# A transformer step on one core: the up projection with its last rows in pairs, and another order of work on ScalarE

**Profile.** The page is one execution under the profiler, slowest core; times in us unless marked ns, Lnnn a source line. Parts: engine busy times, 40 slices in busy tenths (PEclk is TensorE's granted clock), DMA queues, the critical chain, the costliest instruction groups (busy, mean ns, idle before and its releaser), DMA issues. The chain is left out here.

```text
span 600.9 us, 16690 instructions
## 1 busy us (share of the span) xinstructions
PE 568.3 (95%) x6399; PEld 499.6 (83%) x6399; DVE 378.8 (63%) x926; ACT 350.3 (58%) x731; POOL 176.1 (29%) x237
## 2 busy tenths in 40 slices
PE   5889999999999999999999999888988999998997
PEld 5668888888898898898898898778877888887886
DVE  6846876786686776776677777745437436446431
ACT  1335755755756647647647557535785665674841
POOL 5722443443443344344334434501000000000000
PEclk9989999999999999999999999999997999998999
DMA  6960010001102002202002100000000000000000
GB/s 103 263 139 1 2 16 15 0 15 54 52 3 27 0 10 59 52 0 30 0 10 59 39 13 1 1 3 3 4 2 1 3 4 19 2 4 17 3 14 21
DMA packets 36054, 16.00 MB, mean 27 GB/s; under 512 B 24975, under 2 KB 35173, under 8 KB 36010
## 3 DMA queue, kind: packets, MB, share of 16 engines
q1 hardware_dynamic: 35626, 14.59, 10.8%
q0 software_dynamic: 384, 0.79, 0.7%
HBM read 14.37 MB, written 1.01 MB: 26 GB/s over the span
## 5 line engine op out<-in xcount | busy, mean ns | idle before, releaser
L423 POOL TENSOR_TENSOR ps<-ps,mx 128x512 f32<-128x512 f32 x96 | 100.0, 1042 | 173.8 <-DVE mx L869 173.8
L866 DVE TENSOR_TENSOR ps<-banks_s,mask 128x512 f32<-128x512 f32 x96 | 65.5, 682 | 43.2 <-PE banks_s L1322 43.2
L1394 PE MATMUL banks_m<-h1T,w 97*128 97x256 f32 (+1 forms) x384 | 91.4, 379 | 0.9 <-DVE h1T L944 0.8
L561 ACT ACTIVATE pT<-banks_s 128x512 f32<-128x512 f32 x96 | 54.0, 596 | 47.5 <-PE banks_s L1331 47.5
L1394 PEld LDWEIGHTS banks_m<-h1T,w 97*128 97x128 f32 (+1 forms) x384 | 70.0, 189 | 10.3 <-DVE h1T L944 1.0
L652 ACT ACTIVATE ps<-banks_s,jmx 82x164 f32<-82x164 f32 x192 | 58.1, 396 | 33.9 <-DVE jmx L1054 33.9
L555 ACT ACTIVATE ps<-ps 128x512 f32<-128x512 f32 x96 | 60.0, 627 | 21.5 <-POOL ps L423 21.5
L1404 PE MATMUL banks_m<-w,f 128*128 128x192 f32 x384 | 68.9, 330 | 0.0
L869 DVE TENSOR_REDUCE mx<-ps 128x4 f32<-128x512 f32 x96 | 65.9, 686 | 3.3
L1404 PEld LDWEIGHTS banks_m<-w,f 128*128 128x128 f32 x384 | 61.6, 190 | 4.7 <-issue 4.6
L1054 DVE TENSOR_REDUCE jmx<-banks_s 82x3 f32<-82x492 f32 x64 | 38.4, 659 | 33.0 <-PE banks_s L1520 33.0
(11 more groups left out here) (217 smaller groups left out, 1021.4 us busy)
## 6 DMA issues: line engine op xcount, KB each, us to landing
w<-in_w SPq DMA_DIRECT2D x8, 576.0 KB, 4.1
ln<-in_ln SPq DMA_DIRECT2D x8, 192.0 KB, 3.0
jw<-in_jw SPq DMA_DIRECT2D x2, 576.0 KB
hid<-in_patches SPq DMA_DIRECT2D x1, 864.0 KB
out<-jout SPq DMA_DIRECT2D x8, 96.0 KB
wqk<-in_wqkv SPq DMA_DIRECT2D x8, 72.0 KB
wv<-in_wqkv SPq DMA_DIRECT2D x4, 144.0 KB
hid<-in_conv_w SPq DMA_DIRECT2D x1, 576.0 KB
```

Source lines behind the costliest of these rows:

```text
L423: g.tensor_tensor(ps[i][:], ps[i][:], m, ALU.subtract).then_inc(s_centred, 1)
L561: a.activation(pT[i][:].rearrange("p r t -> p (r t)"), turned_bank(i), ACT.Copy).then_inc(s_pT, 1)
L866: v.tensor_tensor(ps[i][:].rearrange("p (u j) t -> p u j t", u=2), score_bank(i).rearrange("p (u j t) -> p u j t", u=2, j=2), m, ALU.add). ...
L1394: i = t.matmul(up_at(y, c)[:, q * 2 * T:(q + 1) * 2 * T], w1[0:kdim(k), k, m * 128:(m + 1) * 128], h1T[0:kdim(k), k, :], start=(k == 0), s ...
```

**Old kernel.**

| | before |
|---|---|
| median of 3 runs | 610.55 us (602.11 to 616.09) |
| the profiled execution's own time | 602.78 us |
| its span in the trace | 600.9 us |
| granted TensorE clock, mean | 0.986 of full speed |
| TensorE matmul busy | 568.3 us (95%) |
| VectorE busy | 378.8 us (63%) |
| ScalarE busy | 350.3 us (58%) |
| GpSimd busy | 176.1 us (29%) |
| up projection, all 384 matmul records | 91.4 us |
| GELU of the text steps, 48 operations | 28.6 us |

**Reference program.**

```python
h = layer_norm(h + a @ Wo[l] + bo[l], ln1_s[l], ln1_b[l])        # a: band attention, 12 heads
f = gelu(h @ W1[l] + b1[l])                                      # up: 192 -> 768
h = layer_norm(h + f @ W2[l] + b2[l], ln2_s[l], ln2_b[l])        # down: 768 -> 192
...
h = concat([image, text], axis=1)                                # 8 x 164 x 192
h = h + attention(layernorm(h))                                  # the joint stage
h = h + ffn(layernorm(h))
```

**Change tried.** The 192 inputs of the up projection are split into 128 and 64 rows. The 64 last rows of even units lie on partitions 0 to 63 and those of odd units on partitions 64 to 127, and `h1` carries its last 64 columns twice so that `h1T` has them on both halves. The bias leaves the product and is given to GELU, which becomes six operations of 256 columns. The copies `hT` and `h1T` go from VectorE to ScalarE, and ScalarE's order around the GELUs changes. The last text step has a form of its own, without pairs, ahead of the joint stage's second scores. `w1` is loaded by five transfers in place of two, and for the next layer once the last GELU, not the last product, is done. These loads are left out here. The parts below are ScalarE's, then VectorE's (from `dve`), then TensorE's (from `pe.wait_ge(s_gelu[0], y)`).

```diff
+        def up_at(y, m):
+            if alone(y):
+                return TXT[(3, 1, 2)[m // 2]][:, m % 2 * 2 * T:m % 2 * 2 * T + 2 * T]
+            at = (0, 2) if m >= 4 else (3, 1)
+            lo = (0, 2 * T)[m in (2, 3, 5)]
+            return TXT[at[m % 2]][:, lo:lo + 2 * T]
+
+        def gelu_of(y, c):
+            return ((0, 1), (2, 3), (4, 5))[c] if alone(y) else ((0, 2), (1, 3), (4, 5))[c]
...
+            def hT_copy(s, first):
+                act.wait_ge(s_hT_ps, s + 1)
+                if not first:
+                    act.wait_ge(s_v_ps, s)
+                a.activation(hT[0:KD, :, :], TXT[2][0:KD, :].rearrange("p (k t) -> p k t", k=KT), ACT.Copy).then_inc(s_hT, 1)
+
+            def h1T_copy(y, first):
+                act.wait_ge(s_h1T_ps, y + 1)
+                if not first:
+                    act.wait_ge(s_up[1], y)
+                a.activation(h1T[:], TXT[1].rearrange("p (k t) -> p k t", k=2), ACT.Copy).then_inc(s_h1T, 1)
...
             def gelu(y, c, first=False):
-                act.wait_ge(s_up[c], y + 1)
+                act.wait_ge(s_up[c // 2], y + 1 + (alone(y) and c == 1))
                 if c == 0 and not first:
                     act.wait_ge(s_down, y)
-                a.activation(f[:, 2 * c:2 * c + 2, :], up_at(y, c).rearrange("p (c t) -> p c t", c=2), ACT.Gelu).then_inc(s_gelu[c], 1)
+                for m in gelu_of(y, c):
+                    i = a.activation(f[:, m, :], up_at(y, m), ACT.Gelu, bias=b1[:, m:m + 1])
+                i.then_inc(s_gelu[c], 1)
...
+                if not last:
+                    hT_copy(s + 1, False)
                 prob_T(s, 2, first)
                 prob_T(s, 3, first)
+                if not first:
+                    h1T_copy(s - 1, second)
...
+                prob(s, 4)
                 if not last:
                     first_queries_and_keys(s + 1, False)
-                prob(s, 4)
+                prob(s, 5)
+                if not first:
+                    a.activation(table[:, 1:2], ones_row[0:1, 0:1], ACT.Gelu)
                 if not last:
                     last_queries(s + 1, False)
-                prob(s, 5)
+                prob_T(s, 4, first)
+                prob_T(s, 5, first)
                 if not first:
                     gelu(s - 1, 0, second)
-                prob_T(s, 4, first)
-                if not first:
                     gelu(s - 1, 1)
-                prob_T(s, 5, first)
-                if not first:
                     gelu(s - 1, 2)
-                    a.activation(table[:], ones_row[0:1, 0:1], ACT.Exp)
+                    a.activation(table[:, 0:1], ones_row[0:1, 0:1], ACT.Exp)
...
+            for c in range(3):
+                gelu(STEPS - 1, c)
+            a.activation(table[:, 0:1], ones_row[0:1, 0:1], ACT.Exp)
+            j_queries_and_values(1, 1, 4)
             j_prob(0, 4, 5, 6, 7)
-            j_prob_T(0, 4, 5)
-            j_queries_and_values(1, 1, 4)
-            j_prob_T(0, 6, 7)
             j_keys(1, 0, 4)
+            j_prob_T(0, 4, 5, 6, 7)
...
-            for c in range(3):
-                gelu(STEPS - 1, c)
-            a.activation(table[:], ones_row[0:1, 0:1], ACT.Exp)
...
-                divided_and_shifted(0, y, ln1, lambda u: h1[:, u, :], s_h1)
+                dve.wait_ge(s_scl[0], y + 1)
+                dve.wait_ge(s_rs[0], y + 1)
+                for lo, hi, at in ((0, D, 0), (128, D, D)):
+                    for u in range(2):
+                        i = v.scalar_tensor_tensor(h1[:, u, at:at + hi - lo], n1[:, u, lo:hi], rs[0][:, u:u + 1], ln1[:, 1, lo:hi], ALU.mult, ALU.add)
+                i.then_inc(s_h1, 1)
...
-                if not last:
-                    hT_copy(s + 1, False)
-                if not first:
-                    h1T_copy(s - 1, second)
...
                     pe.wait_ge(s_gelu[0], y)
+                    pe.wait_ge(s_gelu[2], y)
...
-                transposed(h1, TXT[1], T, s_h1T_ps)
+                for k in range(2):
+                    for u in range(2):
+                        i = t.transpose(TXT[1][:, (2 * k + u) * T:(2 * k + u + 1) * T], h1[:, u, k * 128:(k + 1) * 128], ident[:])
+                i.then_inc(s_h1T_ps, 1)
...
+            def up_first_rows(y, c, keys=True):
...
+                else:
...
+                    if keys:
+                        pe.wait_ge(s_q4, y + 3)
+                        pe.wait_ge(s_k4, y + 3)
+                for m in ((0, 1, 2, 3), (4, 5))[c]:
+                    t.matmul(up_at(y, m), w1[:, m * 128:(m + 1) * 128], h1T[:, 0, :], start=(m not in (2, 3)), stop=False)
...
+            def up_alone(y, c):
...
+                for m in (2 * c, 2 * c + 1):
+                    rows_ = slice(64 * (m % 2), 64 * (m % 2) + 64)
+                    lo = FF + m // 2 * 128
+                    if m % 2:
+                        pe.wait_ge(s_even, c + 1)
+                    t.matmul(up_at(y, m), w1[:, m * 128:(m + 1) * 128], h1T[:, 0, :], start=(m % 2 == 0), stop=False)
+                    i = t.matmul(up_at(y, m), w1[rows_, lo:lo + 128], h1T[rows_, 1, :], start=False, stop=(m % 2 == 1))
+                    if m % 2 == 0:
+                        i.then_inc(s_even, 1)
+                i.then_inc(s_up[c // 2], 1)
...
+            def up_last_rows(y, c):
+
+                for m in ((0, 1, 2, 3), (4, 5))[c]:
+                    rows_ = slice(64 * (m % 2), 64 * (m % 2) + 64)
+                    lo = FF + m // 2 * 128
+                    i = t.matmul(up_at(y, m), w1[rows_, lo:lo + 128], h1T[rows_, 1, :], start=False, stop=(m >= 2))
                 i.then_inc(s_up[c], 1)
...
                 if y is not None:
-                    mlp_up(y, 0)
+                    up_first_rows(y, 0)
                 if not last:
                     project_qk4(s + 1)
                 transpose_probs(s, 4)
-                if y is not None:
-                    mlp_up(y, 1)
                 transpose_probs(s, 5)
                 if y is not None:
-                    mlp_up(y, 2)
+                    up_first_rows(y, 1, not last)
+                    up_last_rows(y, 0)
+                    up_last_rows(y, 1)
...
-            mlp_up(STEPS - 1, 0)
+            for c in range(3):
+                up_alone(STEPS - 1, c)
 
             j_scores(0, 1)
-            mlp_up(STEPS - 1, 1)
-            j_transpose_probs(0, 4, 5)
             pe.wait_ge(j_qv, 3)
             j_project(1, 1, 4, False)
-            j_transpose_probs(0, 6, 7)
             pe.wait_ge(j_qv, 4)
             j_project(1, 0, 4, True)
+            j_transpose_probs(0, 4, 5, 6, 7)
...
-            pe.wait_ge(s_z[1], STEPS)
+            pe.wait_ge(s_gelu[2], STEPS)
...
-            pe.wait_ge(j_va, third(1, 1))
-            mlp_up(STEPS - 1, 2)
```

More of the change, by code:

```diff
@@ L80, in program @@
         eps = sb("eps", [128, 2, 3])
-        table = sb("table", [1, 1])
+        table = sb("table", [1, 2])
         tick = sb("tick", [128, 1])
@@ L86, in program @@
         wo = sb("wo", [KD + 1, KT, D])
-        w1 = sb("w1", [KD + 1, KT, FF])
+        w1 = sb("w1", [128, FF + FF // 2])
+        b1 = sb("b1", [128, FC])
         w2 = sb("w2", [128, FC, D])
@@ L150, in program @@
         n2 = sb("n2", [128, 2, D])
-        h1 = sb("h1", [128, 2, D])
+        h1 = sb("h1", [128, 2, 256])
         h1b = sb("h1b", [128, 2, D])
-        h1T = sb("h1T", [KD + 1, KT, 2 * T])
+        h1T = sb("h1T", [128, 2, 2 * T])
         f = sb("f", [128, FC, 2 * T])
@@ L206, in program, with alone @@
         IMG_AT = (0, 3)
-        def up_at(y, c):
-            return TXT[2] if c == 2 and isinstance(y, int) and y == STEPS - 1 else TXT[(3, 1, 0)[c]]
+        def alone(y):
+            return isinstance(y, int) and y == STEPS - 1
+        def up_at(y, m):
[6 more added lines that the diff above has]
+            return ((0, 1), (2, 3), (4, 5))[c] if alone(y) else ((0, 2), (1, 3), (4, 5))[c]
         def down_at(y):
@@ L277, in program @@
         s_h1, s_h1b, s_h1T_ps, s_h1T = sem("s_h1"), sem("s_h1_with_bias"), sem("s_h1T_psum"), sem("s_h1T")
-        s_up, s_gelu, s_down = sems("s_up_psum", 3), sems("s_gelu", 3), sem("s_down_psum")
+        s_up, s_gelu, s_down = sems("s_up_psum", 2), sems("s_gelu", 3), sem("s_down_psum")
+        s_even = sem("s_even_half_of_up")
         s_stored = sem("s_result_stored")
@@ L318, in _ @@
             sp.dma_start(low_rows[:], a_["low_rows"]).then_inc(s_ident, 16)
-            weights = (("wqk", s_qk_ps), ("wv", s_v_ps), ("wo", s_wo_ps), ("ln1", s_h1b), ("w1", s_up[2]), ("w2", s_z[1]), ("ln2", s_hid))
+            weights = (("wqk", s_qk_ps), ("wv", s_v_ps), ("wo", s_wo_ps), ("ln1", s_h1b), ("w1", s_gelu[2]), ("w2", s_z[1]), ("ln2", s_hid))
             before = {"ln2": PAIRS, "w2": 1}
             each = {"wqk": 2}
-            landings = {"wqk": 144, "wv": 32, "wo": 32, "ln1": 32, "w1": 32, "w2": 16, "ln2": 16}
+            landings = {"wqk": 144, "wv": 32, "wo": 32, "ln1": 32, "w1": 80, "w2": 16, "ln2": 16}
             def load(name, l):
@@ L327, in load @@
```

(45 more changed lines are left out.)

**Predicted.** TensorE's own order of work was taken to set the text step; savings against added waits gave a likeliest loss of 0.25 us per step, some 3.5 us over 14 steps, hence 614 us, range 599 to 624 us.

**After the run.** New time over old: 1.0172, so slower.

The changed kernel takes 615.24 us (median of four runs) against 607.59 us for the kernel before, timed beside it. The ratio is 1.0172, with a 95% interval from 1.011 to 1.0235: it is slower, and whether by more than 2% this timing leaves open. Timed once more, the ratio was 1.0331 (1.0282 to 1.0381), so the sign is settled and the size is not.

A forecast was written before the change was run, and what follows sets the result against it.

The forecast's parts named there:

- The pairs: Text steps' up projection: twelve full records take 2.6 us and twelve in pairs about 1.6 us, saving 1.0 us per step.
- a gap ahead of the scores: At a text step's end, TensorE's 0.50 us wait for ScalarE's copy of the last probabilities was counted as saved.
- The wait for the GELUs: Ahead of a text step's weighing: six GELUs take 2.5 us after the first four units, stalling TensorE about 1.0 us.
- The wait for the queries: First rows of units 4 and 5 wait for last queries behind the GELU table load: 0.4 to 1.0 us more.
- the predicted 0.25 us per step: Likeliest text-step loss, between 0.1 us saved and 0.5 us lost; over 14 steps some 3.5 us.
- The joint stage: The new order in the joint stage was given nothing, neither gain nor loss.
- The strongest way to the other side: Queries and GELUs arrive in time: 1.5 us per step kept, 21 us in all, about 590 us; faster by over 2%: 0.17.

**Why the prediction was right in its sign and wrong in one place.**

**The main cause of the slower kernel.** In each text step TensorE waits for six short GELUs before it may weigh, and this eats more than the paired products save: 1.27 us lost (16.5 us over 13 steps) against 0.74 us saved, so the step grew from 23.14 to 23.66 us, 6.7 us over 13 steps. A run of the changed kernel in which the three GELUs whose banks the weighing overwrites came first, and the weighing waited for these alone, took the step to 22.55 us and the kernel to 600.15 us, ratio 0.9859 (0.9751 to 0.9966) to the kernel before. **The second cause** is the last text step's up projection in one piece ahead of the joint stage's second scores: the stretch from the first to the seventh joint scores grew by 10.0 us in the trace. Putting the old order back, with all else of the change kept, took 612.87 us against 621.76 us in the same rounds, 7 to 9 us less.

**The pairs.** The prediction put the saving at 1.0 us per step, from products over two groups of rows taking less time than over all rows, and added 0.50 us for a gap ahead of the scores. The pairs held: the twelve records of 64 rows go from 202.75 us to the next scores' start at 204.25 us, 1.50 us, against 2.6 us for twelve records at the price of full ones (1.73 us for eight). The Trainium skill's page "TensorE: Matmul & The Clock Gate", in the section "The mechanism" of its part on packing small matmuls, says that products in different row groups overlap; the trace agrees, by those 1.50 us. Together with the gap the sixteen of a step's 24 records that stand behind the last queries and keys went from 3.74 to 2.53 us: 1.21 us saved, not 1.5 us.

**The wait for the GELUs.** The prediction said that six operations of 256 columns take 2.5 us, start after the first four units, and hold the weighing up for about 1.0 us. They took 2.29 us, and the weighing came 2.34 us after the scores began instead of 1.07 us, 1.27 us later. The mechanism was right and its size 0.3 us short, because the last pair hid 0.31 us of them (203.94 to 204.25 us) and not the 0.5 us supposed, and the weighing began 0.36 us after the last GELU's end (206.23 to 206.59 us), which the sum had left out.

**The wait for the queries.** The prediction gave 0.4 to 1.0 us for the first rows of units 4 and 5 behind the GELU table load. The profile puts 0.30 us down to the queries, and the work around them grew by 0.46 us: the lower end. ScalarE's load took the 1.28 us expected. In sum 1.21 us were saved and 0.46 and 1.27 us lost: the predicted 0.25 us per step became 0.52 us, just beyond the 0.5 us that the prediction had as its worst, and 3.5 us became 6.7 us.

**The joint stage.** The step that failed is "I give the new order in the joint stage nothing". The prediction put this term at nothing without a reason. In the trace the second scores came 19.17 us after the first instead of 13.16 us, and this did not come back: where the moved products had filled TensorE's time, it now waited for ScalarE (0.71 and 1.80 us), and behind the second of these waits the granted clock was 0.57 of full speed over 8 us. With the old order put back the stretch from the first to the seventh scores was 64.45 and 63.66 us in two traces, against 73.41 and 75.33 us in two of the changed kernel and 63.46 us before.

**The total.** 614 us was forecast and 615.24 us measured. The nearness is in good part luck: the loss was forecast at 3.5 us and measured at 1.7% and 3.3%, 10 and 20 us, and what hid this is a baseline of 610.55 us that later timings put at 601 to 608 us. The strongest way to the other side, queries and GELUs in time, did not occur in the changed kernel. The run with the other GELU order comes nearest to it: its text steps are 0.59 us shorter than before, not the 1.5 us supposed.

**What stays open.** The old, unpaired product moved in the same way in the kernel before lengthened the stretch from the first to the seventh joint scores by as much in its trace (72.50 us), but the kernel by only 0.4% (-0.1 to 0.9%). Filling TensorE's wait of 1.80 us ahead of the third joint scores with 16 idle products kept the clock at full speed for the 8 us in which it had fallen, but it fell after the next wait, and no time was won that can be measured. Up to those scores the order costs 2.8 us at full clock; how the rest divides between waits and clock is not shown. With the old joint order put back the kernel is still 2.2% slower than before, some 4 us more than the text steps and the form of the last product explain.

**What to carry to other kernels.**

When a saving on the bounding engine shortens the work that hid another engine's turn, look at what that turn releases: here the order of six equal operations was worth 1.11 us in a step of 23.66 us, more than the saving itself. Let the consumer wait only for those results whose buffers it needs, and produce these first. A product that fills another engine's latency is not free to move: count the wait that it leaves behind, and the product's full length at the place where it now stands ahead of everything.

**What the runs showed of the hardware.**

A single wait of under two microseconds was followed by a fall of the granted clock: after 1.80 us of idle TensorE it was 0.57 of full speed over the next 8 us, the key projection of 1.89 us took 3.52 us there, and with that wait filled the clock was 1.00 and the projection took 1.89 us again. The fall then came after a later wait of 1.44 us (0.87 over the next 13 us). The stretch with these waits, from the first to the seventh joint scores, repeats well: 63.5 to 64.5 us in three traces with the old order and 72.5 to 75.3 us in five with the new one. The stretch behind it, whose work is the same in all of them, does not: 130.0 us at a granted clock of 0.99 and 142.3 us at 0.90 in two traces of the changed kernel. So a difference of a few microseconds between two kernels needs repeated rounds.

Splitting an activation into two of half the length, now with a bias, cost a quarter more: six GELUs of 256 columns run in 2.29 us, 0.38 us each, where three of 512 columns had taken 0.60 us each, 1.80 us. The table load of 1.28 us started at 206.25 us, right behind the last GELU's end at 206.23 us, and the next operation at 207.54 us, with no further gap.
